# Softmax in an attention and expert kernel: the reciprocal of the denominator taken on GpSimd instead of on VectorE

### Which function is being tuned?

```python
def _L0_attn_ref(x, Wq, Wk, Wv, Wo, bo, gamma, beta):     # x: (4, 577, 128), 8 heads
    q = (x @ Wq).reshape(b, s, H, K)                      # K = 64
    k = (x @ Wk).reshape(b, s, H, K)
    v = (x @ Wv).reshape(b, s, H, D)                      # D = 128
    scores = jnp.einsum('bqhk,bshk->hbqs', q, k) / np.sqrt(K).astype(np.float32)
    scores = jnp.where(scores == 0, jnp.float32(-1000000000.0), scores)
    att = jax.nn.softmax(scores, axis=-1)                 # the change is in here
    o = jnp.einsum('hbqs,bshd->bqhd', att, v).reshape(b, s, H * D)
    ...
h = _L0_tok_ref(...)                                      # 64 patches and a class token, 65 rows of 128
h = jnp.concatenate([h, txt], axis=1)                     # 65 + 512 = 577 rows for each of 4 images
h = h + _L0_attn_ref(_layernorm(h), ...)
h = h + _L0_ffn_ref(_layernorm(h), ...)                   # each row goes to one of 8 experts
```

### Which lines change?

The reciprocal leaves VectorE. GpSimd now waits for the exponential itself, raises `den` to the power of minus one (`minus_one` is a column that holds -1.0), waits for its own result, and then multiplies as before. Nothing else moves.

```diff
                 for g in range(STEPS):
-                    pool.wait_ge(rden_done, at_step + (g + 1))
+                    pool.wait_ge(exp_done, at_step + (g + 1))
+                    settle_pool()
+                    nc.gpsimd.tensor_tensor(rden[:, g % 2:g % 2 + 1], den[:, g % 2:g % 2 + 1], minus_one[:, :], ALU.pow)\
+                        .then_inc(rden_done, 1)
                     if g >= 2:
                         pool.wait_ge(p_turned, at_step + (g - 1))
+                    pool.wait_ge(rden_done, at_step + (g + 1))
                     settle_pool()
                     nc.gpsimd.tensor_scalar(pn[:, g % 2, 0:S], prob[:, g % 2, :], rden[:, g % 2:g % 2 + 1], 1.0,
                                             ALU.mult, ALU.mult).then_inc(p_normed, 1)
...
-                def reciprocals(g):
-                    dve.wait_ge(exp_done, at_step + (g + 1))
-                    if g >= 2:
-                        dve.wait_ge(p_normed, at_step + (g - 1))
-                    nc.vector.reciprocal(rden[:, g % 2:g % 2 + 1], den[:, g % 2:g % 2 + 1]).then_inc(rden_done, 1)
-
...
                 mask_and_max(0)
                 mask_and_max(1)
-                reciprocals(0)
                 values(3)
-                reciprocals(1)
...
-                    if g >= 2:
-                        reciprocals(g)
```

### What did one profiled run look like?

One profiled execution on the slowest core, in us unless ns is written; L12 is line 12 of the kernel. 1 busy time (PEld: TensorE's weight loads), 2 busy tenths in 40 slices (PEclk: granted clock), 3 DMA queues, 4 the chain that ended last, 5 costly groups with the idle time before them and its releaser, 6 DMA issues.

```text
span 691.0 us, 14939 instructions
## 1 busy us (share of the span) xinstructions
PE 570.1 (83%) x4067; PEld 513.6 (74%) x4068; DVE 499.1 (72%) x1473; ACT 425.8 (62%) x876; POOL 285.4 (41%) x433
## 2 busy tenths in 40 slices
PE   3994988988878998988798998878898997548894
PEld 2982588988855888988478888864898897447783
DVE  0518788889747898876678898847888897455662
ACT  3113688777547788864587788537877786224551
POOL 3103044565411654565025654540455654523333
PEclk9557999999999999999999999999999999768998
DMA  9639990000000000000000000000000000021000
GB/s 254 142 106 291 274 201 1 2 5 5 2 8 1 5 1 3 7 4 7 2 1 6 4 1 6 5 8 1 2 5 4 5 2 5 8 75 45 20 24 9
DMA packets 35189, 26.96 MB, mean 39 GB/s; under 512 B 2389, under 2 KB 31807, under 8 KB 34972
## 3 DMA queue, kind: packets, MB, share of 16 engines
q1 hardware_dynamic: 30620, 21.58, 12.8%
q0 software_dynamic: 1792, 3.02, 1.4%
q10 hardware_dynamic: 2688, 1.32, 0.9%
HBM read 12.90 MB, written 13.74 MB: 39 GB/s over the span
## 4 chain that ended last, share of the span: by engine, by line
issue 31%; PE 24%; DVE 17%; POOL 14%; ACT 4%; DMA 3%; DVEq 2%; SPq 2%; POOLq 1%; ACTq 0%
POOL pn L603 7%; PE O L1160 7%; PE PT L1150 4%; PE SL L1133 3%; DVE zero_mark L849 3%; DMA h_row<-in_txt_dram 2%; POOL stat L555 2%; PE SL L1179 2%; PE SL L1225 2%; DVE score L856 2%; PE O L1235 2%; PE SL L1169 2%; PE Q L1120 2%; POOL spread L552 1%; DVE QS L822 1%
## 5 line engine op out<-in xcount | busy, mean ns | idle before, releaser
L603 POOL TENSOR_SCALAR pn<-prob,rden 128x577 f32<-128x577 f32 x160 | 129.2, 808 | 261.2 <-DVE rden L840 235.8
L1160 PE MATMUL O<-V,pT 128*128 128x128 f32 (+1 forms) x1600 | 210.4, 279 | 7.4 <-DVE y_row L723 7.4
L1160 PEld LDWEIGHTS O<-V,pT 128*128 128x128 f32 (+1 forms) x1600 | 195.4, 195 | 11.6 <-issue 10.8
L856 DVE CUSTOM_DVE_ANT_0 score<-score,zero_mark 128x577 f32<-128x577 f32 x160 | 134.3, 839 | 12.3 <-DVE zero_mark L849 9.3
L419 ACT ACTIVATE prob<-score,rmax 128x577 f32<-128x577 f32 x160 | 123.9, 774 | 20.3 <-DVE rmax L856 19.2
L1150 PE MATMUL PT<-ident,pn 128*128 128x128 f32 (+1 forms) x800 | 118.7, 280 | 17.6 <-POOL pn L603 17.6
L412 ACT ACTIVATE score<-SL 128x577 f32<-128x577 f32 x160 | 104.5, 653 | 19.1 <-PE SL L1133 5.9
L1150 PEld LDWEIGHTS PT<-ident,pn 128*128 128x128 f32 (+1 forms) x800 | 92.9, 144 | 23.3 <-POOL pn L603 22.8
L1133 PE MATMUL SL<-KHL,QS 128*128 128x290 f32 x320 | 105.3, 343 | 4.4 <-ACT score L412 1.7
L426 ACT ACTIVATE pT<-PT 128x640 f32<-128x640 f32 x80 | 56.2, 703 | 67.4 <-PE PT L1150 65.9
L849 DVE TENSOR_SCALAR zero_mark<-score 128x577 f32<-128x577 f32 x160 | 91.5, 572 | 6.2 <-ACT score L412 4.7
(11 more groups left out here) (169 smaller groups left out, 817.7 us busy)
## 6 DMA issues: line engine op xcount, KB each, us to landing
rows_by_expert<-blank SPq DMA_DIRECT2D x8, 1254.0 KB, 13.9
stage<-in_x_dram SPq DMA_DIRECT2D x12, 196.0 KB
stage<-in_L_ffn_W_dram SPq DMA_DIRECT2D x1, 2048.0 KB, 8.8
stage<-in_L_tok_W_dram SPq DMA_DIRECT2D x1, 1176.0 KB, 5.8
V<-rows_by_expert SPq DMA_DIRECT2D x17, 66.0 KB, 1.8
h_row<-in_txt_dram ACTq DMA_DIRECT2D x4, 256.0 KB, 13.8
V<-in_L_attn_Wv_dram SPq DMA_DIRECT2D x1, 512.0 KB, 7.1
V<-in_L_attn_Wo_dram SPq DMA_DIRECT2D x1, 512.0 KB, 12.8
```

The costliest lines, as they stand in the source:

```text
L603: nc.gpsimd.tensor_scalar(pn[:, g % 2, 0:S], prob[:, g % 2, :], rden[:, g % 2:g % 2 + 1], 1.0, ALU.mult, ALU.mult).then_inc(p_normed, 1)
L856: nc.vector.tensor_tensor_reduce(score[:, g % 2, :], score[:, g % 2, :], zero_mark[:, :], -(K ** -0.5), 3e38, ALU.add, ALU.min, rmax[:, g ...
L1160: last = nc.tensor.matmul(O[:, 0:D], pT[0:n, g % 2, t * P:(t + 1) * P], Vt[0:n, t, h * D:(h + 1) * D], start=(h == 0 and t == 0), stop=(h ...
```

### What were the times without the change?

| | us |
|---|---|
| median of 3 runs | 690.16 |
| lowest, highest | 686.61, 691.28 |
| span of the profiled execution | 691.0 |
| TensorE matmul busy (PE) | 570.1 (83%) |
| VectorE busy (DVE) | 499.1 (72%) |
| ScalarE busy (ACT) | 425.8 (62%) |
| GpSimd busy (POOL) | 285.4 (41%) |
| GpSimd's multiplications into `pn` (L603), 160 of them | 129.2 |
| VectorE's reciprocals (L840), 160 of them, 157 ns the median | 80.1 to 588.9 in the span |

### What did the forecast say?

GpSimd's order was taken to bound one stretch of each tile, TensorE the other; 2.1 us net a tile over 20 tiles added 42 us to 690, giving 732 us, range 715 to 746.

### What happened to the run time?

Run time went up by 5.2%.

With the change the kernel takes 727.29 us (median of 4 runs, 722.95 to 732.04), beside 690.72 us for the kernel before (4 runs, 686.61 to 692.04): a ratio of 1.0523, 95% interval 1.0461 to 1.0585. It is slower by 36.6 us. The profiled execution has a span of 725.8 us.

A forecast was written before the change was run, and what follows sets the result against it.

The forecast's parts named there:

- Three powers a tile lie on the chain, 2.5 us.: In GpSimd's stretch, powers of steps 6, 7 and next tile's step 0 lengthen its chain of waits, 2.5 us per tile.
- The price of 0.82 us for one: Each power on GpSimd costs 0.55 us to run plus 0.27 us before an instruction waiting for its result starts.
- Where TensorE is the limit the power hides.: In each tile's stretch with TensorE busy 12.20 of 13.0 us, GpSimd has room, so the 0.82 us power costs nothing.
- VectorE's reciprocals end neither stretch; the earlier start at step 5 gives back 0.2 to 0.4 us.: Removing VectorE's reciprocals relieves no limit; only step 5's power starting earlier returns some 0.2 to 0.4 us a tile.
- The sum: Powers' 2.5 us less step 5's return, counted as 2.1 us net a tile, 42 us over 20 tiles.
- The strongest way to the other side: VectorE truly limits GpSimd's stretch; its relief saves up to 0.3 us a tile, near 684 us; faster by over 1%: 0.04.

### Why was the prediction right, and where its steps missed?

The kernel was forecast at 732 us, within 715 to 746, and took 727.3 us beside 690.7 before. **The main cause is GpSimd's order of work in a part of each tile of 8 steps.** From step 5 to step 0 of the next tile GpSimd also stages and scatters rows and runs a normalisation, TensorE waits for its multiplications, and every power put between them delays those behind it. With the power on GpSimd in these four steps alone (5, 6, 7, 0) and VectorE's reciprocal in the others, the kernel took 727.3 us, the whole loss; with it in steps 1, 2 and 3 alone, 692.2 us beside 689.8. About 7 of the 36.6 us, an estimate, come by TensorE's clock: in the attention loop it stood at 1.2 GHz for 44.4 us, and for 23.9 before.

- **"Three powers a tile lie on the chain, 2.5 us."** Right. The gaps between the multiplications of steps 5, 6, 7 and 0 grew from 8.93 to 11.44 us, by 2.51 us on average. The price of 0.82 us for one was right only in sum, by luck: the three held GpSimd for 1.18, 0.83 and 1.31 us in one tile, 3.3 us instead of 2.5, and shorter neighbours made up for the difference.
- **"Where TensorE is the limit the power hides."** Nearly right in steps 1 to 3, wrong in step 4. With the power in steps 1 to 4 alone the kernel took 704.3 us, 15.5 us over the kernel before; without step 4 that was 692.2 us, 2.4 us over it. An image (5 tiles) with as much time at the lower clock took 1.2 us more with the power in steps 1 to 3 and 2.0 us more again with step 4. Behind the multiplication of step 4 GpSimd computes a small power of a normalisation, VectorE idles until it is there, and the maximum and exponential of later steps follow. GpSimd's share of busy time is low in TensorE's stretch (4.15 of 12.1 us), but its latency is on the path in this step.
- **"VectorE's reciprocals end neither stretch; the earlier start at step 5 gives back 0.2 to 0.4 us."** This is the step that failed. The reciprocal of step 5 stood on VectorE behind the scaling and the maximum of step 6, and GpSimd sat idle 1.37 us for it. Without any reciprocal, with the multiplication released straight by the exponential (the reciprocal is left out of the computation), the kernel took 671.4 us, 17.5 us or 0.9 us a tile less than before; that run took the reciprocals of all steps away and does not single out step 5. In the kernel with the change the gap ahead of step 5 shrank by 0.63 us, twice what was counted. And with the power in steps 6, 7 and 0 alone, so without that relief at step 5, the kernel took 746.3 us, 19 us more than with step 5's too (on another chip, where the kernel before took 1 us more).
- **The sum.** The forecast took 49 us of cost and 7 us of return. The runs show about 56 us (727.3 with the powers, 671.4 without them or any reciprocal) and 17.5 us. Both terms were too small, by 7 and some 10 us, and that they partly cancel is why 42 us was close to the measured 36.6. What a power takes longer than a multiplication is 25.5 us of their cost: with a multiplication of the same shape in their place (no reciprocal is computed then), which took 348 ns on average instead of 737, the kernel took 701.8 us. The other 30.4 us are what even that operation costs there.
- **The strongest way to the other side** was VectorE's relief at 0.3 us a tile. It exists and is three times as large, but the powers cost three times what it gives.
- **TensorE's clock** stood at nothing in the forecast, without a reason. The tile read for the sum lay at the end of an image and took 23.0 us, with a granted clock of 0.87 in its second stretch. The other tiles take 21.7 us at the full clock, and with the change 23.4 us at the full clock and 24.5 where its mean is 0.93. At the full clock the change costs 1.6 us a tile, 32 us for 20 tiles, and not 2.1; the lower clock adds some 7. So the 42 us came near the measured 36.6 with a term missing and two others too small. That is luck in part.

### What carries over to other kernels?

The mean busy share says little about where an engine has room: GpSimd stood at 41%, and the same power cost under 0.1 us in each of three steps of a tile and 0.8 us on average in three others. Before an operation moves to another engine, read that engine's order step by step, and look also at what waits behind its results, since a mostly idle engine can be on the path by latency. Price both halves of a move by themselves, the work added and the wait removed, because a good net can hide two errors: 56 and 17.5 us were measured here where 49 and 7 had been counted. And compare the granted clock of both kernels over the same part, not in one tile alone: part of a loss can be time at the lower clock.

### What did the runs show of the hardware?

A 128x1 power on GpSimd has no fixed time. In the kernel with the change the 160 of them took 737 ns on average. The 46 that began while VectorE was idle took 0.54 to 0.57 us. The 57 that began during VectorE's 128x577 maximum, which reads two tiles from SBUF, took 0.61 to 1.31 us and ended 0.40 to 0.71 us after it; all 15 of over 1 us are among these. Kernel after, the two engines in order of time:

```profile
323.12 0.76 DVE L854 CUSTOM_DVE_ANT_0 score<-score,zero_mark 128x577 f32<-128x577 f32 x1 [0.19 <-DVE zero_mark L847]
323.19 1.30 POOL L601 TENSOR_TENSOR rden<-den,minus_one 128x1 f32<-128x1 f32 x1
```

VectorE's maximum began 0.07 us earlier and ended at 323.88; the power ended at 324.49, 0.61 us after it, about its undisturbed 0.55 us. So it looks as if it waited for VectorE's whole instruction and then ran; that is a reading of these times and not shown by a run of its own. The Trainium skill states this in SBUF — State Buffer, section "Who interferes with whom": a VectorE instruction with two SBUF inputs contends with a GpSimd instruction that reads SBUF, and the issue order decides which of the two is blocked. The rows above agree. Which operation of the stretch meets VectorE shifts with the schedule: the cast took 0.79 us in the kernel before and 0.19 in this one. No run took the overlap away alone, so how much of the 36.6 us it accounts for stays open.
